# Linear attention by padded values with a per-head column of ones, and the window band zeroed by GpSimd instead of TensorE

## The chip, the cores and the metric

The kernel runs on the eight cores of one Trainium2 chip. Each pair of cores works on one of four sequences: both cores of a pair compute the first layer for the whole sequence, and each computes the second layer for its own half of the query rows. The metric is the device time of the slowest core in microseconds. The program is launched once and no core waits for another.

## The reference, cut to what matters

One sequence is x of 1024 rows and 128 columns. Layer 0 normalises it and feeds two attentions of 16 heads with 8 columns each:

```python
def _swa(xn, ...):       # window attention, W = 128
    scores = einsum('bhnre,bhnse->bhnrs', qb, kc) / sqrt(E)
    band = (s >= r + 1) & (s <= r + W)        # s over two blocks of keys
    scores = where(mask, scores, -1e30); attn = softmax(scores)
    out = einsum('bhnrs,bhnse->bhnre', attn, vc); return out @ Wp + bp
def _linattn(xn, ...):   # chunks of 128 rows, state S (8 x 8), z (8) per head
    A = einsum('bhce,bhde->bhcd', qi, ki) * tril
    num = einsum('bhce,bhef->bhcf', qi, S) + einsum('bhcd,bhdf->bhcf', A, vi)
    den = einsum('bhce,bhe->bhc', qi, z) + A.sum(-1)
    o = num / (den[..., None] + 1e-06)
    S = S + einsum('bhce,bhcf->bhef', ki, vi); z = z + ki.sum(2)
x1 = x + (attn_out + ssm_out) @ Wo + bo ; x1 = x1 + mlp(ln(x1))
```

A ternary-weight gated unit (hidden width 512, with its own normalisation) follows from the same normalised input, and then layer 1, a causal attention of 16 heads with 64 columns and a feed-forward part with FP4 quantisation.

## The kernel before, in words

Each engine has its own queue in an order written by hand, and the queues meet at semaphores. PSUM is four pairs of banks; the table `JOBS` says which pair a wide product fills and which engine drains it. A function `turn` issues unread products: matmuls of a constant tile whose result nobody reads.

**The window attention** has 32 units, `NU`: eight blocks of 128 query rows (`n`) times four groups of four heads (`u`). TensorE's loop runs over k. In step k it computes the scores of unit k (`unit_scores`), from which VectorE takes row maxima (`unit_max`, L1005 to L1011: a copy under mask and a maximum), then the transposed scores of unit k - 7 less the maxima (`unit_keys`), then the values of unit k - 9 (`unit_values`). Scores and keys share a ring of three PSUM pairs. With `MASK_ON_PE` true `unit_keys` ends with two products that add -1e30 outside the band. ScalarE takes the exponential of the unit into one of four buffers `pt` (L689) and later empties the block's sums (`evac_num`, L674). The values `vaug` are padded: nine columns per head, the ninth being one, so the product gives numerators and denominators at once. Every fourth unit VectorE splits the maxima into two parts (`split_max`, L1023) and TensorE transposes them. Six unread products are issued per step while k is below 9. Between its units VectorE works on the linear attention (`beside_window`): the prefix sums of the states, a scan over the keys and its product with the queries.

Ahead of the loop TensorE fills the job `kv` (the state increments), VectorE masks it (L979), and then TensorE issues fifty unread products with waits for the first small copies of `qst` and `kst`, which SyncE issues (L430).

**The linear attention** follows. GpSimd makes four masked copies of a chunk's queries (`mask_queries`, L536). Per chunk TensorE computes the scores of the 16 heads in four banks of 128x512; VectorE multiplies each by the triangular mask into `am` (L1065); TensorE multiplies with the values `val`, which gives for each head all heads' columns; VectorE picks the right quarter by a product with a mask (L1047), sums it (L1071), adds the part from the state (L1074) and multiplies by the reciprocal of the denominator (L1091, L1076). The products of the ternary unit (`wfc`) and their Gelu (L707) lie in between, two per chunk. Denominators (`den`) and the part from the states (`inter`) are two wide jobs ahead of the loop. `divide` (L1032 to L1039) divides the window attention's sums, which TensorE transposed at L1410. VectorE normalises the hidden rows (L1104, L1110) near the end of the loop, with a power by GpSimd (L487). Then come `attT`, `sumT`, the hidden transposes and `mixed`.

## Time and profile before

| | us |
|---|---|
| median of 3 runs | 514.23 |
| lowest and highest | 512.56, 520.31 |
| the profiled execution | 514.21 |
| its span on the slowest core | 512.4 |
| busy: TensorE matmuls, VectorE, ScalarE, GpSimd | 415.1, 304.6, 231.5, 188.1 |

The profile is one execution, read on its slowest core. A span runs from the first to the last instruction. PE is TensorE, DVE VectorE, ACT ScalarE, POOL GpSimd, SP SyncE. The granted clock is TensorE's, as a share of its full speed. Matmuls of 32-bit type are recorded as more than one piece.

### The profile page before, as it was taken

To read this page: it belongs to the slowest core of one execution; us is meant where nothing else is said; L and a number is where in the kernel's file an instruction comes from. 1 tells how busy PE (TensorE), PEld (TensorE's weight loads), DVE (VectorE), ACT (ScalarE), POOL (GpSimd) and SP (SyncE) were. 2 spreads that over 40 slices of the span, in tenths; PEclk is the share of its full clock that TensorE was granted. 3 is DMA by queue.
4 is the path that set the end of the run, shared out by engine and by line. 5 is a ranking of instruction groups with operands and counts; after the bars stand their busy time and mean duration, and the time that the engine had idled before them with its cause. 6 is when DMAs were issued, how large, how long until landed. Compare 5 with 4: busy or idle time off the path is not lost.

```text
span 512.4 us, 7601 instructions; the slowest of 8 cores (501.4 to 512.4 us)
## 1 busy us (share of the span) xinstructions
PE 415.1 (81%) x3027; PEld 300.2 (59%) x3027; DVE 304.6 (59%) x519; ACT 231.5 (45%) x414; POOL 188.1 (37%) x124
## 2 busy tenths in 40 slices
PE   0397898999996544588765879998998899999985
PEld 0266665666661110157464558886786778778875
DVE  3344677346247667738763376665666657766653
ACT  1260033345543122043511456765767776755663
POOL 6582000000002000117958980593000994797000
PEclk9999977569999865678995799999999999999999
DMA  7013400000055000000000000000000000000000
GB/s 210 22 35 94 121 1 1 1 2 3 2 146 103 0 0 0 0 2 0 1 1 1 0 0 2 1 0 1 0 3 1 0 1 1 1 1 1 0 2 20
DMA packets 6130, 10.02 MB, mean 20 GB/s; under 512 B 1296, under 2 KB 4432, under 8 KB 5712
## 3 DMA queue, kind: packets, MB, share of 16 engines
q1 hardware_dynamic: 5520, 8.34, 6.3%
q10 hardware_dynamic: 576, 1.20, 0.8%
q8 instruction: 24, 0.39, 0.3%
q14 instruction: 10, 0.08, 0.1%
HBM read 6.13 MB, written 0.26 MB: 12 GB/s over the span
## 4 chain that ended last, share of the span: by engine, by line
PE 57%; DVE 22%; ACT 7%; issue 6%; POOL 6%; DMA 2%; DVEq 0%; ACTq 0%; POOLq 0%
PE pair L1226 48%; PE pair L1568 5%; DVE probs L1065 2%; DVE pair L1010 2%; DMA xs<-x 2%; ACT probs L760 2%; POOL fp_w L601 1%; DVE red L1071 1%; DVE wmax L1011 1%; POOL st L487 1%; DVE tmp L878 1%; PE pair L1578 1%; ACT L760 1%; PE pair L1253 1%; ACT pt_hi L768 1%
## 5 line engine op out<-in xcount | busy, mean ns | idle before, releaser
L1168 DVE TENSOR_TENSOR pt_lo<-pair,pt_hi 128x512 fp32r<-128x512 f32 x80 | 53.8, 689 | 41.1 <-ACT pt_hi L768 41.1
L768 ACT ACTIVATE pt_hi<-pair 128x512 fp32r<-128x512 f32 x80 | 46.1, 596 | 50.7 <-PE pair L1568 50.7
L1151 DVE TENSOR_REDUCE nm<-pair 128x1 f32<-128x1024 f32 (+1 forms) x64 | 52.3, 816 | 12.1 <-PE pair L1226 12.1
L760 ACT ACTIVATE probs<-pair,nm 128x1024 f32<-128x1024 f32 (+1 forms) x64 | 50.7, 793 | 8.5 <-DVE nm L1151 8.4
L1226 PE MATMUL pair<-pt_hi,vhl 128*128 128x256 f32 (+2 forms) x128 | 49.6, 404 | 2.6 <-DVE pt_lo L1168 2.6
L1226 PE MATMUL pair<-x_hi,y_hi 128*128 128x512 f32 x96 | 41.5, 433 | 9.9 <-DVE y_lo L1145 5.5
L536 POOL TENSOR_TENSOR x<-work,cst 128x512 f32<-128x512 f32 x3 | 3.1, 1039 | 119.6 <-PE pair L1226 116.1
L1568 PE MATMUL pair<-cst,probs 128*128 128x128 f32 x320 | 45.4, 272 | 0.9 <-DVE hh L1188 0.9
L689 ACT ACTIVATE probs<-pair 128x1024 f32<-128x1024 f32 x28 | 28.7, 1025 | 38.4 <-PE pair L1226 38.4
L601 POOL TENSOR_SCALAR fp_w<-fp_a 128x704 f32<-128x704 f32 (+2 forms) x20 | 43.2, 2160 | 1.8
L585 POOL TENSOR_TENSOR fp_a<-fp_a,qsc 128x704 f32<-128x704 f32 (+2 forms) x4 | 5.9, 1486 | 96.8 <-DVE qsc L902 55.0
L1226 PE MATMUL pair<-pt_lo,vhl 128*128 128x256 f32 (+2 forms) x128 | 40.6, 323 | 0.0
L1568 PEld LDWEIGHTS pair<-cst,probs 128*128 128x128 f32 x320 | 37.7, 140 | 2.2 <-issue 1.1
L1226 PE MATMUL pair<-x_hi,y_lo 128*128 128x512 f32 x96 | 34.7, 362 | 0.0
L1226 PE MATMUL pair<-x_lo,y_hi 128*128 128x512 f32 x96 | 34.6, 360 | 0.0
L1010 DVE COPY_PREDICATED pair<-cst,pair 128x512 f32<-128x512 int32 x28 | 19.4, 691 | 24.7 <-issue 24.7
L1226 PEld LDWEIGHTS pair<-pt_hi,vhl 128*128 128x128 f32 x128 | 24.4, 191 | 8.2 <-DVE pt_lo L1168 4.3
L1065 DVE TENSOR_TENSOR probs<-pair,cst 128x512 f32<-128x512 f32 x32 | 20.8, 672 | 13.0 <-PE pair L1226 13.0
L1226 PEld LDWEIGHTS pair<-x_hi,y_hi 128*128 128x128 f32 x96 | 18.4, 191 | 15.5 <-ACT probs L760 5.4
L1226 PEld LDWEIGHTS pair<-pt_lo,vhl 128*128 128x128 f32 x128 | 24.3, 190 | 4.0 <-issue 3.3
L1226 PE MATMUL pair<-negm,ones_r 32*128 32x256 f32 (+1 forms) x128 | 26.0, 400 | 0.2 <-DVE wmax L1011 0.2
L1226 PE MATMUL pair<-qst,kst 32*128 32x128 f32 x240 | 24.2, 277 | 0.0
(268 smaller groups left out, 970.4 us busy)
## 6 DMA issues: line engine op xcount, KB each, us to landing
wts<-wtab SPq DMA_DIRECT2D x1, 1216.0 KB, 13.8
hw<-head_w SPq DMA_DIRECT2D x1, 1024.0 KB, 6.7
wo<-wo_t SPq DMA_DIRECT2D x2, 512.0 KB, 11.9
qst<-q_hi SPq DMA_DIRECT2D x8, 96.0 KB, 2.3
kst<-k_hi SPq DMA_DIRECT2D x8, 96.0 KB, 2.3
cst<-ctab ACTq DMA_DIRECT2D x1, 523.0 KB, 9.3
xs<-x SPq DMA_DIRECT2D x1, 512.0 KB, 7.8
wv<-wv_t SPq DMA_DIRECT2D x1, 512.0 KB, 9.0
```

Source lines behind the costliest of these rows:

```text
L487: pool.tensor_tensor(dst, src, mhalf[:, :], ALU.pow).then_inc(rstd_out.sem, 1)
L585: flink(pool.tensor_tensor(b3(fa_), b3(fa_), scale(1), ALU.mult))
L601: flink(pool.tensor_scalar((fz0 if n == 3 else fz1)[:, 0:size], fa_, op, None, ALU.is_gt))
L689: act.activation(p[:, :, :, :].rearrange("p a h q -> p (a h q)"), S.rearrange("p a h q -> p (a h q)"), ACT.Exp, scale=WIN_SCALE)\
L760: act.activation(pb[i % 2][:, P_AT[j]:P_AT[j] + WIDTH[j]], scores_of(j), ACT.Exp, bias=nm1[:, i % 2, j:j + 1], accum_out=dn1[:, i % 2, j:j ...
L768: act.activation(pt_hi[n % NPT][:, P:5 * P], t_bank(p, g), ACT.Copy).then_inc(t_hi, 1)
L1010: link(dve.copy_predicated(S[:, :, P:2 * P], bcm(cst[:, C_JGT:C_JGT + P].bitcast(I32), 4), before))
L1065: dve.tensor_tensor(am[s % 8][:, :, :], bank(s % 4).rearrange("p (j r) -> p j r", j=GH), bcm(cst[:, C_KLE:C_KLE + P], GH), ALU.mult).then_ ...
L1151: dve.tensor_reduce(nm1[:, i % 2, j:j + 1], scores_of(j), X, ALU.max, negate=True).then_inc(s_max, 1)
L1168: dve.tensor_tensor(pt_lo[n % NPT][:, P:5 * P], t_bank(p, g), pt_hi[n % NPT][:, P:5 * P], ALU.subtract).then_inc(t_lo, 1)
L1226: return pe.matmul(o, lhsT, rhs, start=start, stop=stop, **kw)
L1568: ins = pe.transpose(t_bank(p, g)[:, at:at + P], pb[p % 2][:, P_AT[j] + kb * P:P_AT[j] + (kb + 1) * P], ident)
```

## The change

The band is no longer added by TensorE. GpSimd zeroes the exponentials outside it with a select per half of a unit, between the exponential and the values. Unread products are issued six per step through the fifteenth step and one per step after that, up to step 38; they were six per step for nine steps.

The linear attention uses the form of the window attention. The values get a ninth column of one per head (`val`), are copied by ScalarE into four zero-padded arrays `vlin`, and numerators and denominators come out of one set of products of 128 columns. The state of each chunk is one product of 128x144 and is added up by VectorE inside the loop; its part is accumulated in the same PSUM bank. Three of a chunk's four score banks are masked by VectorE, the fourth is copied by ScalarE and zeroed by GpSimd. ScalarE empties the result; at the end it is transposed, divided by VectorE and transposed back. The jobs `kv`, `den` and `inter`, the scan, and the picking and summing go away. The normalisation of the hidden rows moves behind the divisions; their squares are spread over the last chunks on ScalarE.

```diff
-     ("den", "v", 2), ("inter", "a", 3),
-     ("attT", "a", 1), ("sumT", "a", 0), ("fT_0", "a", 1), ("mixed", "v", 2), ("fT_1", "a", 3), ("fT_2", "a", 0), ("fT_3", "a", 1),
+     ("ktok", "a", 0),
+     ("attT", "a", 2), ("linT", "a", 3), ("sumT", "a", 0), ("fT_0", "a", 1), ("mixed", "v", 2), ("fT_1", "a", 3), ("fT_2", "a", 0), ("fT_3", "a", 1),
      ("ffn", "a", 3), ("hT", "a", 2)]
...
 NSET = 5
-MASK_ON_PE = True
+MASK_ON_PE = False
...
+            vlin = [w.rearrange("p (t a c) -> p t a c", t=T, a=4) for w in (z0, z1, z2, z3)]
+            ltok = xaT[:, :].rearrange("p (t a c) -> p t a c", t=T, a=4)
+            lnum = [w.rearrange("p (t k c) -> p t k c", t=T // 2, k=2) for w in (kaT, interT)]
             num = sb0("num", [P, T, 2, C])
...
                 drained(pool, b, "xaT")
...
+                    for u in (2 - 2 * k, 3 - 2 * k):
+                        pool.memset(vlin[u][:, :, :, :], 0.0).then_inc(vlin_zero, 1)
                 def mask_queries(n):
...
                             .then_inc(win_cut.sem, 1)
-                for n in range(3, T):
-                    mask_queries(n)
+                for n in range(T):
+                    pool.wait_ge(*lin_copy(b, n + 1))
+                    a = am[(4 * n + 3) % 8]
+                    pool.affine_select(a, a, pattern=[[0, GH], [1, P]], base=0, channel_multiplier=-1,
+                                       compare_op=ALU.is_ge, fill=zero_reg).then_inc(lin_zeroed.sem, 1)
+                    if n + 3 < T:
+                        mask_queries(n + 3)
...
+                act.wait_ge(vlin_zero, 4)
+                drained(act, b, "v1")
+                for u in range(4):
+                    act.activation(vlin[u][:, :, :, V_AT[u]:V_AT[u] + E0 + 1], val[:, :, u::4, :], ACT.Copy)\
+                       .then_inc(vlin_set, 1)
...
-                for t in range(T):
-                    act.wait_ge(*fc_full(b, t + 1))
-                    act.activation(hid[:, t, :], bank(4 + t % 2), ACT.Gelu, accum_out=hst[:, 0, t:t + 1])\
-                       .then_inc(fc_gelu.sem, 1)
-                act.wait_ge(*hid_mean(b, 1))
-                for t in range(T):
-                    ins = act.activation(h_sq[t], hid[:, t, :], ACT.Square, bias=hst[:, 1, t:t + 1],
-                                         accum_out=hst[:, 2, t:t + 1])
-                ins.then_inc(hid_sq.sem, 1)
+                for n in range(T + 1):
+                    if n < T:
+                        act.wait_ge(*lin_a(b, 4 * n + 4))
+                        if n >= 2:
+                            act.wait_ge(*lin_pv(b, n - 1))
+                        act.activation(am[(4 * n + 3) % 8].rearrange("p j r -> p (j r)"), bank(3), ACT.Copy)\
+                           .then_inc(lin_copy.sem, 1)
+                    for t in range(2 * n, min(2 * n + 2, T)):
+                        act.wait_ge(*fc_full(b, t + 1))
+                        act.activation(hid[:, t, :], bank(4 + t % 2), ACT.Gelu, accum_out=hst[:, 0, t:t + 1])\
+                           .then_inc(fc_gelu.sem, 1)
+                    m = n - 1
+                    if m >= 0:
...
-                    dve.tensor_tensor(val[:, 4 * k:4 * k + 4, :], m[:, :, C:2 * C],
-                                      bcm(row[:, R_BV + C:R_BV + 2 * C], 4), ALU.add).then_inc(by_v.sem, 1)
-                full("kv")
-                dve.tensor_tensor(tmp[:, 0:T - 1, :], jtiles("kv")[:, 0:T - 1, :],
-                                  bcm(cst[:, C_BLK:C_BLK + P], T - 1), ALU.mult).then_inc(by_v.sem, 1)
-                def beside_window(s):
-                    if s == 5:
...
-                def lin_extract(n):
-                    at = slice(n * P, (n + 1) * P)
-                    dve.wait_ge(*lin_pv(b, 4 * n + 4))
-                    link(dve.tensor_reduce(red[:, :], pick(n), X, ALU.add))
-                    src = red
-                    if n:
-                        link(dve.tensor_tensor(red2[:, :], red[:, :], interT[:, at], ALU.add))
-                        src = red2
-                    dve.tensor_tensor(linT[:, at], src[:, :], rdenT[:, at], ALU.mult).then_inc(lin_out.sem, 1)
...
+                    dve.tensor_scalar(rdn[:, ts, :, 0:3], dens, 1e-6, None, ALU.add)
+                    link(dve.tensor_scalar(rdn[:, ts, :, 3], m[:, :, C + 8::32], 1e-6, None, ALU.add))
+                    link(dve.reciprocal(rdn[:, ts, :, :], rdn[:, ts, :, :]))
...
+                        ins = dve.tensor_tensor(
+                            ltok[:, ts, :, E0 * u:E0 * u + E0],
+                            m[:, :, at:at + C].rearrange("p t (a c) -> p t a c", a=4)[:, :, :, V_AT[u]:V_AT[u] + E0],
+                            rdn[:, ts, :, u].unsqueeze(3).broadcast_to([P, 4, 4, E0]), ALU.mult)
+                    ins.then_inc(lin_tok.sem, 1)
...
+                def add_state(n):
+                    dve.wait_ge(*kv_full(b, n + 1))
+                    kv = bank(6 + n % 2)[:, 2 * C:2 * C + H0 * (E0 + 1)].rearrange("p (h e) -> p h e", e=E0 + 1)
+                    own_head = cst[:, C_BLK:C_BLK + P:E0].unsqueeze(2).broadcast_to([P, H0, E0 + 1])
+                    if n == 0:
+                        dve.tensor_tensor(state[:, 0, :].rearrange("p (h e) -> p h e", e=E0 + 1), kv, own_head, ALU.mult)\
...
+                    dve.wait_ge(*state_step(b, n))
+                    link(dve.tensor_tensor(kv_in[:, :, :], kv, own_head, ALU.mult))
+                    dve.tensor_tensor(state[:, n, :], state[:, n - 1, :], kv_in[:, :, :].rearrange("p h e -> p (h e)"),
+                                      ALU.add).then_inc(state_step.sem, 1)
+                for n in range(T):
+                    for g in range(3):
+                        dve.wait_ge(*lin_a(b, 4 * n + g + 1))
+                        if n >= 2:
+                            dve.wait_ge(*lin_pv(b, n - 1))
+                        dve.tensor_tensor(am[(4 * n + g) % 8], bank(g).rearrange("p (j r) -> p j r", j=GH),
+                                          bcm(cst[:, C_KLE:C_KLE + P], GH), ALU.mult).then_inc(lin_am.sem, 1)
+                    if n == 0:
+                        for h in range(2):
+                            divide(h)
+                    if n < T - 1:
+                        add_state(n)
+                    if n == 4:
                         dve.wait_ge(*fc_gelu(b, T))
                         dve.tensor_scalar(hst[:, 1, :], hst[:, 0, :], -1.0 / FF, None, ALU.mult)\
...
-                    if s == 14:
+                    if n == 5:
...
+                divide_linear(0)
+                divide_linear(1)
+                dve.wait_ge(*hid_sq(b, 1))
...
+                dve.wait_ge(*rstd_out(b, 3))
+                for t in range(T):
+                    dve.tensor_scalar(hid[:, t, :], hid[:, t, :], hst[:, 1, t:t + 1], hst[:, 4, t:t + 1],
+                                      ALU.add, ALU.mult).then_inc(hid_norm.sem, 1)
...
-                begin("kv")
-                turn(16, jflat("kv")[:, 0:2 * P])
-                drained(pe, b, "ktok")
...
-                for n in range(T - 1):
-                    ins = mm(jtiles("kv")[:, n, :], ktok[:, n, :], val[:, n, :])
-                end(ins)
-                drained(pe, b, "kv")
...
-                    if k < LAG + 2:
-                        turn(6, bank(6)[:, 2 * P:4 * P], start=False)
...
+                    if k < LAG:
+                        turn(6, bank(6)[:, 0:2 * P])
+                    elif k < NU + LAG:
+                        turn(1 if k >= LAG + 8 else 6, bank(6 + (k - LAG) // 4 % 2)[:, 2 * P:4 * P], start=False)
...
-                pe.wait_ge(*feat(b, 3))
-                wide("den", cst[:, C_BLK:C_BLK + P], z2)
...
-                begin("inter")
-                pe.wait_ge(*state_step(b, T - 2))
-                for n in range(1, T):
-                    ins = mm(jtiles("inter")[:, n, :], state[:, n, :], qf[:, n * P:(n + 1) * P])
...
+                def linear_scores(n):
+                    pe.wait_ge(*qfm_ready(b, n + 1))
+                    if n:
+                        pe.wait_ge(*lin_am(b, 3 * n))
+                        pe.wait_ge(*lin_copy(b, n))
+                    for g in range(4):
+                        rows = slice(32 * g, 32 * g + 32)
+                        mm(bank(g), kf[rows, n * P:(n + 1) * P],
+                           qfm[n % 3][rows, :, :].rearrange("p j r -> p (j r)")).then_inc(lin_a.sem, 1)
...
+                def chunk_state(n):
+                    if n < 2:
+                        pe.wait_ge(*att_tok(b, 2))
+                    else:
+                        pe.wait_ge(*lin_num(b, n - 1))
+                    if n == 0:
+                        pe.wait_ge(val_one, 1)
+                        drained(pe, b, "ktok")
+                    mm(bank(6 + n % 2)[:, 2 * C:2 * C + H0 * (E0 + 1)], ktok[:, n, :],
...
+                def linear_values(n):
+                    pe.wait_ge(*lin_am(b, 3 * n + 3))
+                    pe.wait_ge(*lin_zeroed(b, n + 1))
+                    if n == 0:
+                        pe.wait_ge(vlin_set, 4)
+                    if n < T - 1:
+                        pe.wait_ge(*state_step(b, n + 1))
+                    if n >= 2:
+                        pe.wait_ge(*lin_num(b, n - 1))
+                    first = True
+                    for u in range(4):
+                        at = C if u == 3 else 0
+                        for g in range(4):
+                            ins = mm(bank(6 + n % 2)[32 * g:32 * g + 32, at:at + C], vlin[u][:, n, g, :],
+                                     am[(4 * n + g) % 8][:, u, :], start=(u == 0), skip_group_check=True)
+                    if n:
+                        for at, lo, w in ((0, 0, 27), (C, 27, 9)):
+                            for g in range(4):
+                                s = 36 * g + lo
+                                ins = mm(bank(6 + n % 2)[32 * g:32 * g + w, at:at + C], state[:, n - 1, s:s + w],
+                                         qf[:, n * P:(n + 1) * P], start=False, skip_group_check=True)
+                    ins.then_inc(lin_pv.sem, 1)
...
+                linear_scores(0)
+                pe.wait_ge(*num_in(b, 4))
+                token_major(2, [num[:, n, :, :] for n in range(4)]).then_inc(num_tr.sem, 1)
+                pe.wait_ge(*num_in(b, 8))
+                token_major(3, [num[:, n, :, :] for n in range(4, 8)]).then_inc(num_tr.sem, 1)
                 for n in range(T + 1):
...
+                    if 0 < n < T:
+                        linear_scores(n)
                     for t in range(2 * n, min(2 * n + 2, T)):
...
+                        hidden(t)
+                    if n < T - 1:
+                        chunk_state(n)
+                    if n:
+                        linear_values(n - 1)
...
+                pe.wait_ge(*fc_gelu(b, T))
...
+                pe.wait_ge(*lin_am(b, 3 * T))
+                pe.wait_ge(*lin_copy(b, T))
+                pe.wait_ge(*lin_num(b, 4))
+                token_major(0, [lnum[0][:, n, :, :] for n in range(4)]).then_inc(lin_tr.sem, 1)
+                pe.wait_ge(*lin_num(b, 8))
+                token_major(1, [lnum[1][:, n, :, :] for n in range(4)]).then_inc(lin_tr.sem, 1)
+                begin("linT")
+                for t in range(T):
+                    if t % 4 == 0:
+                        pe.wait_ge(*lin_tok(b, t // 4 + 1))
+                    ins = pe.transpose(jtiles("linT")[:, t, :], ltok[:, t, :, :].rearrange("p a c -> p (a c)"), ident)
+                end(ins)
...
+                drained(pe, b, "linT")
+                for a in range(2):
+                    at = slice(a * 512, (a + 1) * 512)
+                    ins = mm(jflat("sumT")[:, at], wts[:, W_OS:W_OS + C], linT[:, at], start=False)
```

## Rows read from the trace of the kernel before

**Rows 1.** Spans of the cores: span, mean granted clock.

```profile
core 3: 512.4 us, clock 0.898
core 4: 501.4 us, clock 0.925
```

**Rows 2.** Busy time by stretch, core 3: PE, PEld, DVE, ACT, POOL, clock, DMA, GB/s.

```profile
82.00:110.00 28.00, 27.97 (x276) 17.93 (x280) 12.65 (x29) 9.72 (x12) 0.00 (x0) 0.53 0.01 1
110.00:146.80 36.80, 36.70 (x607) 24.44 (x599) 14.76 (x36) 20.20 (x25) 0.00 (x0) 0.99 0.01 2
146.80:228.80 82.00, 49.72 (x225) 18.83 (x222) 54.96 (x108) 18.23 (x42) 6.85 (x6) 0.75 0.16 39
```

**Rows 3.** Chain of waits, window stage: start us, us, what.

```profile
94.81 13.87 PE pair L1226 x128
...
118.46 8.05 PE pair L1226 x128
...
126.95 7.97 PE pair L1226 x124
```

**Rows 4.** Timeline, 42 to 64 us: start us, us, engine, line, operation.

```profile
42.24 2.44 SPq L430 DMA_DIRECT2D kst<-k_lo  x4
...
42.94 0.67 DVE L976 TENSOR_TENSOR val<-pair,row 128x512 f32<-128x512 f32 x1
...
48.34 5.63 PE L1226 MATMUL pair<-spin 128*128 128x256 bf16 x50 [1.19 <-DVE tmp L979]
...
57.22 2.45 SPq L430 DMA_DIRECT2D kst<-k_lo  x4
```

**Rows 5.** DMA issues: queue, operation, count, size of each, us to landing.

```profile
kst<-k_lo SPq DMA_DIRECT2D x4, 32.0 KB, 1.9
```

**Rows 6.** Timeline of TensorE, one unit at the upper level.

```profile
119.97 0.60 PE L1226 MATMUL pair<-band_b,ident_b 128*128 128x512 bf16 x2
120.51 0.64 PE L1226 MATMUL pair<-probs,work 128*32 128x128 f32 x16
```

**Rows 7.** Groups of VectorE, window stage: xcount | busy us, mean ns | idle before.

```profile
L1011 DVE TENSOR_REDUCE wmax<-pair 128x4 f32<-128x512 f32 x32 | 22.1, 691 | 1.1
```

**Rows 8.** Groups of GpSimd, whole span, columns as in rows 7.

```profile
L601 POOL TENSOR_SCALAR fp_w<-fp_a 128x512 f32<-128x512 f32 x5 | 7.4, 1489 | 0.4
...
L589 POOL TENSOR_SCALAR fp_y<-fp_a 128x1120 f32<-128x1120 f32 x1 | 4.1, 4104 | 0.1
...
L536 POOL TENSOR_TENSOR s<-work,cst 128x512 f32<-128x512 f32 x3 | 3.1, 1040 | 14.9 <-PE pair L1226 14.9
...
L479 POOL MEMSET probs<- 128x512 f32 x1 | 0.5, 524 | 0.0
```

**Rows 9.** Groups of VectorE, 146.8 to 228.8 us.

```profile
L1065 DVE TENSOR_TENSOR probs<-pair,cst 128x512 f32<-128x512 f32 x32 | 20.8, 672 | 13.0 <-PE pair L1226 13.0
L1071 DVE TENSOR_REDUCE red<-probs 128x128 f32<-128x512 f32 x8 | 8.2, 1021 | 0.3
```

**Rows 10.** Timeline, 146 to 168 us.

```profile
146.77 1.97 PE L1410 MATMUL pair<-cst,num 128*128 128x128 f32 x16
...
148.68 1.14 DVE L1039 TENSOR_TENSOR tmp<-pair,rdn 128x64 f32<-128x64 f32 x8
...
163.55 1.14 PE L1226 MATMUL pair<-gate,work 32*128 32x512 f32 x8 [2.96 <-DVE probs L1065]
...
164.62 1.98 PE L1226 MATMUL pair<-wts,xnT 128*128 128x512 f32 x4
```

**Rows 11.** Timeline, 205 to 226 us.

```profile
205.32 1.66 POOL L487 TENSOR_TENSOR hst<-hst,mhalf 128x8 f32<-128x8 f32 x1 [19.66 <-DVE hst L1104]
...
208.67 0.54 DVE L1110 TENSOR_SCALAR big<-big,hst 128x512 f32<-128x512 f32 x1
...
225.44 1.12 ACT L724 ACTIVATE sumT<-pair,bsum 128x1024 f32<-128x1024 f32 x1 [5.50 <-PE pair L1226]
```

**Rows 12.** Timeline of VectorE, 234 to 239 us.

```profile
234.47 3.77 DVE L878 TENSOR_TENSOR tmp<-sumT 128x1024 f32<-128x1024 f32 x1
```

More of the change, by code:

```diff
@@ L722, in _ @@
                 act.activation(winT, jflat("attT"), ACT.Copy).then_inc(by_a.sem, 1)
+                full("linT")
+                act.activation(linT[:, :], jflat("linT"), ACT.Copy).then_inc(by_a.sem, 1)
                 full("sumT")
@@ L1078, in _, with divide_linear @@
-                full("den")
-                dve.tensor_scalar(z1[:, :], jflat("den"), 1e-6, None, ALU.add).then_inc(by_v.sem, 1)
-                for s in range(4 * T + 4):
-                    if s < 4 * T:
-                        lin_evac(s)
-                    if s == 9:
-                        drained(dve, b, "inter")
-                    if s % 4 == 1 and s // 4 < T:
-                        at = slice(s // 4 * P, (s // 4 + 1) * P)
-                        if s == 1:
-                            drained(dve, b, "den")
-                        own[0] += 1
-                        dve.reciprocal(rdenT[:, at], z1[:, at]).then_inc(v_own, 1)
-                    if s >= 6 and s % 4 == 2 and s // 4 - 1 < T:
-                        lin_extract(s // 4 - 1)
-                    if s == 18:
+                def divide_linear(h):
+                    dve.wait_ge(*lin_tr(b, h + 1))
+                    m = flat(h).rearrange("p (t c) -> p t c", t=4)
+                    ts = slice(4 * h, 4 * h + 4)
+                    dens = m[:, :, 0:C].rearrange("p t (a c) -> p t a c", a=4)[:, :, :, 8:27:9]
+                    dve.tensor_scalar(rdn[:, ts, :, 0:3], dens, 1e-6, None, ALU.add)
[8 more added lines that the diff above has]
+                    ins.then_inc(lin_tok.sem, 1)
@@ new lines, in _, with token_major @@
+                    if k < LAG:
+                        turn(6, bank(6)[:, 0:2 * P])
+                    elif k < NU + LAG:
+                        turn(1 if k >= LAG + 8 else 6, bank(6 + (k - LAG) // 4 % 2)[:, 2 * P:4 * P], start=False)
+                for i in range(NU - 3, NU):
+                    pe.wait_ge(*win_exp(b, i + 1))
+                def token_major(at, blocks):
+                    for n, w in enumerate(blocks):
+                        for k in range(2):
+                            ins = pe.transpose(flat(at)[:, (2 * n + k) * C:(2 * n + k + 1) * C], w[:, k, :], ident)
+                    return ins
@@ new lines, in linear_values @@
+                def linear_values(n):
[8 more added lines that the diff above has]
+                    first = True
+                    for u in range(4):
+                        at = C if u == 3 else 0
+                        for g in range(4):
[8 more added lines that the diff above has]
+                    ins.then_inc(lin_pv.sem, 1)
@@ L1463, in _ @@
                     at = slice(a * 512, (a + 1) * 512)
[L1464 to L1466 removed]
+                    mm(jflat("sumT")[:, at], wts[:, W_PA:W_PA + C], winT[:, at], stop=False)
+                drained(pe, b, "linT")
+                for a in range(2):
+                    at = slice(a * 512, (a + 1) * 512)
+                    ins = mm(jflat("sumT")[:, at], wts[:, W_OS:W_OS + C], linT[:, at], start=False)
                 end(ins)
```

145 lines of the change are left out of this document (48 added, 97 removed).

## The prediction

> **What bounds the kernel now.** I read the spans of the cores first, then busy time by stage, then the chain of waits, then single operations. The slowest core needs 512.4 us, the fastest 501.4, and the granted clock goes with it, 0.898 against 0.925 [rows 1]. The profiled execution took 514.21 us; the median of the runs shown is 514.23, so the sum below stands on the median too.
>
> The diff touches the window attention (53.9 to 146.8 us) and the linear attention up to the point where `mixed` is full (228.8) [rows 2]. In the window stage TensorE is busy all the time from 82 us on, first at a granted clock of 0.53 (the lower level, 1.2 GHz, most of the time), then at 0.99. The reader is to see in the chain that one piece of 128 recorded products takes 13.87 us at the lower level and 8.05 at the upper, and that four units (quarters of a block of 128 rows) lie between 118.46 and 126.95 us, 2.12 us each [rows 3]. In the linear stage no engine is full: VectorE is busy 55.0 of 82.0 us and TensorE 49.7, at clock 0.75 [rows 2]. They wait for each other.
>
> **Start of the window stage.** The `kv` job goes, with its sixteen unread products, its seven products and the mask on VectorE that the rest waits for. The last addition of `v1` is done at 43.6; TensorE's fifty unread products start at 48.34 and take 5.63 us. The last small copy of the stack is issued by 44.7 us [rows 4] and lands 1.9 us later [rows 5], so it does not hold them: after the change they run from 43.7 to 49.3, and the stage starts 4.6 us earlier. Unit 8 needs the large copies, whose last issue ends at 59.67 us [rows 4], landed by 62, about when unit 8 comes up. GpSimd gains four memsets of 128x1024 here (about 1 us each, twice the row of 128x512) and a column of ones, ScalarE four small copies; both engines are idle until the first exponential. I cost them at nothing; without that cover it would be 6 us.
>
> **TensorE and VectorE per unit.** The two band products go, 0.54 us from start to start at the upper level [rows 6]. A unit then costs 2.12 - 0.54 = 1.58 us, 1.7 with one unread product (5.63 / 50 = 0.113 us) and 2.26 with six, which holds for eight units. Ahead of the first transposes VectorE sets the pace, so unread products there cost nothing: per unit it has a maximum of 0.69 us [rows 7] and a masked copy of the same size. It also loses the state sums, a scan and a product. Its own pace becomes 2 x 0.69 plus a split of the maxima per block, 1.6 us, and 1.75 with the wait for scores.
>
> **GpSimd per unit.** It zeroes both halves of the exponentials, 128x512 each, in 28 units and one half in four: 60 selects, and the values of a unit wait for them. No row shows such a select. Nearest rows [rows 8]: a memset of that size 0.52 us (no input), a product 1.04 us (two inputs), a compare with a constant 1.49 us, and a compare of 128x1120 that took 4.10, which is 1.87 us for 512. So the bounds are 0.52 and 1.87, far apart. A select has one input and one output, which puts its traffic between memset and product, and its arithmetic is a compare; between the memset and the plain compare lies about 1.0, and I take the product's 1.04. The first exponential is ready at 62.0 us (49.3, seven units at 1.38, the first maxima, keys and exponential). Then 4 x 1.1 + 56 x 1.07 + three query masks of 1.04 = 67.4 us, and the last values 0.7: the window ends at 130.2 instead of 146.8, 16.6 us earlier. GpSimd sets the pace, 2.15 us a unit against TensorE's 1.7. Behind a late select stand only the values of that unit and, four units on, the next exponential in its buffer.
>
> By a rule of the Trainium skill (GPSIMD Engine Reference, Performance pitfalls for Q7 kernels) a compare-and-select body takes 1.03 to 2.03 cycles an element, an estimate of 0.44 to 0.87 us here; the sum would be that of the first rival.
>
> **The linear stage.** Per chunk VectorE loses one of four evacuations (0.67), a product with the group mask of the same size, its reduction (1.02) [rows 9], two small steps and a reciprocal; it gains two steps of 128x144. Three evacuations and the state are left, 2.6 us. ScalarE takes over the fourth evacuation and one of 128x256, GpSimd one select; both have room. TensorE: scores 1.14, two hidden products 1.98 [rows 10], chunk state 0.3, values 0.64 as a unit's are [rows 6], state values 0.35: 4.4 us in the first four chunks, 2.4 after. In time, from the window's end W: scores and transposes (16 in 1.97 us), then two divisions of 1.9 each on VectorE (eight small products of 1.14 in all, and reciprocals) ahead of the hidden products, so the scores of chunk 1 begin at W + 8. Three TensorE-bound chunks bring W + 21. Four chunks then go by scores and three evacuations, 1.14 + 0.14 + 3 x 0.67 = 3.3 each, 13.2, plus the FP4 scales on VectorE (a maximum over 128x1024 and four small steps, 2.5 estimated from the sizes) and the last values: W + 37, and 1 more at the lower clock level, which is likely as TensorE idles like today: W + 38.
>
> Late next is a new serial tail: `attT` and the second half of the transposes at the lower level (2.0 each), its division (2.2), then the deviation of the hidden rows on VectorE and GpSimd (0.2, a power of 1.66, 8 x 0.53 and gaps, 6.5) [rows 11], hidden transposes and `mixed` (2.0 each). The path over `linT` and `sumT` (transposes, two copies of 1.1, products of 2.0) is shorter and lies beside it. Sum: 38 + 4 + 2.2 + 6.5 + 4 = 54.7, less 1.7 because `attT` overlaps the last copy: W + 53. Today it is W + 82. Gain 29 us, uncertain by 4 either way.
>
> **Sum.** 514.2 - 16.6 - 29 = 468.6 us. The rest of the kernel is left as it is.
>
> **Rivals.**
> *Cheap select.* At 0.8 us or less TensorE and VectorE set the pace. Unit 7 comes up at 60.4; 8 x 2.26 + 17 x 1.75 + 12 (keys and values only) end the window at 120.3, ten less: 459 us. For: the memset. Against: no GpSimd operation with an input of this size is under 1.04.
> *Select as dear as the compare.* At 1.49 us: 62 + 4 x 1.5 + 56 x 1.52 + 3.8 = 157, so +10 - 29: 495 us. For: the compare is the nearest arithmetic.
> *Slower.* The place is the select between exponential and values. At 1.87 us the window ends at 62 + 7.5 + 56 x 1.9 + 3.8 = 180, so +33 - 29: 518 us. It decides from 1.83 us a select on, where the window loses what the linear stage gains; 2% slower comes at about 2.0. Against: that row is a step of twice the size, run beside a busy VectorE.
> *Clock.* GpSimd's pace leaves TensorE idle for a fifth. Today the level fell near 82 us and came back only near 110, though the engine was busy throughout [rows 2]. A unit at the lower level is 3.65 - 0.93 + 0.2 = 2.9 us (by 13.87 / 8.05), 0.75 over GpSimd's pace: 7 us for ten units and some 8 in the TensorE-bound chunks, 484 us. Against: the unread products go on to the end, and the fastest core shows the higher mean.
> *Port.* A VectorE product of two SBUF tensors begun within GpSimd's 4.10 us compare took 3.77 us [rows 12]. The two small split steps of a block now meet a GpSimd that is nearly always busy; if each waits for two selects, VectorE's unit becomes 1.43 + 1.05 = 2.5, +10 us: 479. Against: the long steps read PSUM, and a wait for one select fits under 2.15. By the Trainium skill (SBUF — State Buffer, two separate sides) the shared pair of ports is an exclusive lock for a whole instruction; the trace agrees with its 3.77 us.
>
> **How the numbers follow.** Chances: forecast 0.48, cheap select 0.20, dear select 0.12, clock 0.08, port 0.04, slower 0.08. Predicted 469. The range 450 to 497 takes in the cheap select with the linear stage better than summed, and the dear select; the slow one is left out. Faster by over 2% (under 504; 2% is about what runs of this kernel can tell) 0.92; of the last rival half lies within 2% and half beyond, 0.04 each.
>
> **What would show it.** Selects near 1.0 us and GpSimd busy from 62 to 130 us: the pace. Exponentials released by TensorE every 1.7 us instead: the cheap case. Unit 0's scores at 49.3: the start. Scores of chunks 1 to 7 spaced by 4.4, then 3.3 us, and `mixed` full 53 us after the last values: the linear stage. Wrong would be: the lower clock level for 20 us in the window stage, split steps of over 1 us, or selects above 1.5 us.

## The result

The changed kernel takes 475.41 us in the median of ten runs (473.05 to 494.08), against 513.71 for the kernel before in the same series (512.29 to 520.31): a ratio of 0.925, with a 95% interval of 0.923 to 0.928. 469 was predicted, with a range of 450 to 497. The total lies close to the forecast; what happens in the window stage is not what the forecast says. Medians and ranges here take in all runs; ratios leave out the runs in which one die was over 1% slower than the other at a lower clock, or which lay over 1.5% above the fastest of their kernel.

The profiled execution took 475.26 us. Spans of the cores, with the mean granted clock:

```profile
core 1: 473.0 us, clock 0.929
...
core 3: 460.1 us, clock 0.963
```

Core 1 is the slowest, core 3 the fastest; they differ by the clock, as before [rows 1]. I split each span at three points: the first scores of the window stage, the start of the last copy of `num` (where I put the stage's end), and `mixed` full.

| us | before, slowest core (3) | before, core 4, without a long stretch at the lower level | after, core 1 | after, core 3 | forecast |
|---|---|---|---|---|---|
| window stage starts | 53.9 | 52.6 | 47.4 | 48.0 | 49.3 |
| window stage ends | 146.9 | 133.2 | 135.6 | 127.0 | 130.2 |
| from there to `mixed` full | 81.9 | 84.5 | 50.9 | 50.4 | 53 |
| rest of the span | 283.6 | 283.7 | 286.5 | 282.7 | 283.6 |

The window stage itself takes 79 us on core 3 and 80.6 on core 4 of before. So most of its gain is the earlier start; 31 to 34 us come from the linear stage.

**The selects.** The exponentials and the selects behind them, groups on the page of after (busy us, mean ns | idle before, what ended it):

```profile
L712 ACT ACTIVATE probs<-pair 128x1024 f32<-128x1024 f32 x28 | 28.7, 1025 | 29.3 <-PE pair L1239 29.3
...
L561 POOL TENSOR_SCALAR_AFFINE_SELECT probs<-probs 128x512 f32<-128x512 f32 x32 | 20.3, 635 | 27.8 <-ACT probs L709 27.8
...
L559 POOL TENSOR_SCALAR_AFFINE_SELECT probs<-probs 128x512 f32<-128x512 f32 x28 | 17.8, 634 | 26.5 <-ACT probs L712 26.5
```

A select of 128x512 takes 0.635 us, not 1.04, and GpSimd waits for ScalarE, which waits for TensorE. By the Trainium skill (GPSIMD Engine Reference, Performance pitfalls for Q7 kernels) a compare-and-select body takes 1.03 to 2.03 cycles an element, an estimate of 0.44 to 0.87 us; the trace agrees with its 0.635. My own choice from [rows 8] was the wrong one.

**The window stage.** The chain of waits of after (start us, us, what), first core 1, then core 3:

```profile
59.15 0.58 SPq L438
...
59.77 2.33 DMA kst<-k_lo
...
66.86 13.44 PE pair L1239 x107
...
93.17 7.30 PE pair L1239 x128
100.46 0.59 PE pair L1341 x4
```

```profile
59.47 2.27 DMA kst<-k_lo
...
61.88 3.58 PE pair L1239 x26
```

Both pass through a transfer, the last of the large copies into `kst`. Ahead of it the chain is SyncE's queue (SPq), which issues the copies one behind the other, most in 0.58 us. Then four units are one piece and one block of transposed maxima (L1341). At the upper level they cost 7.30 + 0.59 us, 1.97 a unit (before 2.12 [rows 3]). At the lower one core 1's first such piece takes 13.44. Busy time of core 1 by stretch (PE, PEld, DVE, ACT, POOL, granted clock, DMA share, GB/s), then of core 3:

```profile
62.00:87.00 25.00, 24.77 (x212) 16.75 (x213) 10.40 (x25) 7.36 (x10) 6.17 (x11) 0.50 0.00 1
87.00:135.60 48.60, 47.61 (x824) 35.83 (x825) 27.01 (x61) 28.72 (x36) 32.80 (x53) 0.98 0.05 14
```

```profile
49.90:127.50 77.60, 72.76 (x1114) 53.45 (x1112) 47.28 (x108) 37.52 (x48) 39.62 (x63) 0.96 0.11 30
127.50:177.50 50.00, 41.88 (x545) 26.30 (x538) 32.12 (x87) 26.67 (x57) 12.79 (x15) 1.00 0.24 55
```

Core 1 stays at the lower level for 25 us right behind the transfer. GpSimd is busy for 39.6 of 77.6 us on core 3: it isn't the pace. The last row is core 3's linear stage, TensorE busy for 41.9 of 50 us (before 49.7 of 82 [rows 2]).

**What TensorE waits for.** Timeline of core 3 as unit 8 comes up, and of core 1 in a steady unit (start us, us, engine, line, operation):

```profile
59.54 0.69 DVE L1025 TENSOR_REDUCE wmax<-pair 128x4 f32<-128x512 f32 x1
...
61.88 0.58 PE L1239 MATMUL pair<-kst,qst 32*128 32x256 f32 x2 [2.32 <-DMA kst<-k_lo]
```

```profile
101.77 0.39 PE L1239 MATMUL pair<-kst,qst 32*128 32x256 f32 x2
...
103.04 0.69 DVE L1025 TENSOR_REDUCE wmax<-pair 128x4 f32<-128x512 f32 x1
...
103.19 0.28 PE L1239 MATMUL pair<-spin 128*128 128x256 bf16 x1
...
103.41 0.51 PE L1239 MATMUL pair<-kst,qst 32*128 32x256 f32 x4
103.79 0.39 PE L1239 MATMUL pair<-negm,ones_r 32*128 32x256 f32 x2
...
105.42 0.39 PE L1239 MATMUL pair<-kst,qst 32*128 32x256 f32 x2
```

Unit 8 stands for 2.32 us until the copies have landed. About 1.6 us of this are the copies' alone: the keys of the same step also need VectorE's maximum, which ends at 60.23. In the steady unit VectorE's maximum ends at 103.73 and the products of the keys begin at 103.79, 0.38 us behind their scores (103.41). In the units next to it the keys follow their scores at once. So the scores start 1.64 us apart, then 2.01: TensorE runs up against VectorE's masked copy and maximum in every second unit, and with 0.59 us for a block's maxima the mean is the 1.97. The unread product takes 0.22 us from its start to the next one's.

**The linear stage.** Starts of the chunks' scores on core 3, four of the eight (timeline):

```profile
134.11 1.14 PE L1239 MATMUL pair<-s,work 32*128 32x512 f32 x8
138.35 1.14 PE L1239 MATMUL pair<-gate,work 32*128 32x512 f32 x8
...
147.71 1.14 PE L1239 MATMUL pair<-s,work 32*128 32x512 f32 x8
150.85 1.14 PE L1239 MATMUL pair<-gate,work 32*128 32x512 f32 x8
```

Chunk 1 begins 7.1 us after the window's end (forecast 8). The spacings are 4.24, 4.68 and 4.68 (forecast 4.4), then 3.14 and 3.12 (forecast 3.3), and 4.86 where the FP4 scales stand on VectorE. `mixed` is full 50.4 us after the window's end.

### The profile page after: what moved, and what is told of

Same layout as the page of the kernel before. It is cut to its first block, busy times and chain, and to the rows that moved or that the text cites. A ratio compares the mean times of both kernels' runs of the same rounds, so it can differ in the third digit from the quotient of the medians.

```text
span 473.0 us, 8255 instructions; the slowest of 8 cores (460.1 to 473.0 us)
## 1 busy us (share of the span) xinstructions
PE 401.4 (85%) x3317; PEld 307.0 (65%) x3317; DVE 275.9 (58%) x488; ACT 240.6 (51%) x434; POOL 233.9 (49%) x197
## 4 chain that ended last, share of the span: by engine, by line
PE 55%; POOL 13%; DVE 13%; ACT 8%; issue 4%; SPq 4%; DMA 2%; POOLq 0%; DVEq 0%; ACTq 0%
PE pair L1239 47%; PE pair L1617 4%; SPq L438 4%; POOL fp_w L618 4%; POOL fp_y L616 2%; DMA xs<-x 2%; ACT probs L795 2%; POOL st L495 1%; DVE tmp L913 1%; POOL fp_z L612 1%; DVE probs L1102 1%; PE pair L1266 1%; ACT L795 1%; PE pair L1341 1%; PE pair L1627 1%
## 5 line engine op out<-in xcount | busy, mean ns | idle before, releaser
L561 POOL TENSOR_SCALAR_AFFINE_SELECT probs<-probs 128x512 f32<-128x512 f32 x32 | 20.3, 635 | 27.8 <-ACT probs L709 27.8
L1239 PE MATMUL pair<-spin 128*128 128x256 bf16 x180 | 31.5, 311 | 0.9 <-DVE val L1011 0.9
L559 POOL TENSOR_SCALAR_AFFINE_SELECT probs<-probs 128x512 f32<-128x512 f32 x28 | 17.8, 634 | 26.5 <-ACT probs L712 26.5
L1102 DVE TENSOR_TENSOR probs<-pair,cst 128x512 f32<-128x512 f32 x24 | 15.1, 684 | 21.1 <-PE pair L1239 21.1
```

What stands on the lines that cost most here:

```text
L561: pool.affine_select(p[:, :, 1, :], p[:, :, 1, :], pattern=[[0, 4], [1, P]], base=0, channel_multiplier=-1, compare_op=ALU.is_ge, fill=zer ...
L1102: dve.tensor_tensor(am[(4 * n + g) % 8], bank(g).rearrange("p (j r) -> p j r", j=GH), bcm(cst[:, C_KLE:C_KLE + P], GH), ALU.mult).then_inc ...
L1239: return pe.matmul(o, lhsT, rhs, start=start, stop=stop, **kw)
```

## The experiments

Theory A, formed from these rows: the unit is set by TensorE together with VectorE's maximum; the selects are hidden; the rest of the loss against the cheap-select rival (459) is the wait for the large copies and the lower level behind it. Each run also shows what one part of the change is worth alone. Ratios are to the kernel before, timed beside them.

**Bands back on TensorE (e1_band_on_pe).** In after:

```diff
-MASK_ON_PE = False
+MASK_ON_PE = True
```

> The changed kernel with the band back on TensorE (two products per unit) and no select in the window stage. Theory A, TensorE paces the window stage at 1.97 us a unit and the selects of 0.635 us lie beside it: the two products add 0.54 us a unit, the stage grows by some 15 to 17 us and the kernel comes to 488 to 493 us. Theory B, the way exponential, two selects, values sets the pace: without the selects the units go at about 2.1 us as in the kernel before, +4 us, about 480 us. Either way the linear stage stays at 50 to 53 us.

Measured: 481.45 us, ratio 0.936 (0.930 to 0.942), 6 us more than the change. The chain of its slowest core:

```profile
93.82 8.71 PE pair L1239 x132
102.53 0.44 PE pair L1341 x4
```

A unit is 2.29 us, 0.32 more than without the bands, not the 0.54 of start-to-start time in [rows 6]: part of the band products stood in time in which TensorE now waits. 2.29 less the 2.12 of before leaves 0.17 us for the one unread product, where 0.113 was taken from fifty in a row and the timeline above shows 0.22. By its time the run fits theory B (about 480) and not A (488 to 493), since A counted 0.54; e6 below speaks against B's mechanism.

**The select alone (e2_before_select).** In before, and nothing else:

```diff
-MASK_ON_PE = True
+MASK_ON_PE = False
```

> The kernel before with the band zeroed by GpSimd and nothing else changed. Theory A: each unit loses 0.54 us on TensorE, 17 us in all, less what VectorE's scan and state steps hold up in the first ten units: 498 to 502 us. Rival: TensorE with less work falls to the lower clock level more often and the gain is eaten: 508 to 515 us. The linear stage stays at 82 to 86 us.

Measured: 525.46 us, ratio 1.022 (1.017 to 1.027): slower than before, by about 2%. The chain of core 1 in the window stage, and its busy time in a stretch:

```profile
99.99 10.00 PE pair L1226 x120
109.99 1.04 PE pair L1336 x4
```

```profile
75.00:149.00 74.00, 73.08 (x861) 56.60 (x859) 31.18 (x70) 32.96 (x40) 38.75 (x57) 0.50 0.04 12
```

TensorE is busy for 73.1 of 74 us and yet has the lower level throughout; a unit is 2.76 us. On the eight cores the level falls between 60 and 80 us and does not come back in the stage. The rival had named the fall (508 to 515 us), but not that it lasts; theory A did not have it.

**The unread products as before (e5_unread_as_before).** In after:

```diff
-                    elif k < NU + LAG:
-                        turn(1 if k >= LAG + 8 else 6, bank(...)[:, 2 * P:4 * P], start=False)
+                    elif k < LAG + 2:
+                        turn(6, bank(...)[:, 2 * P:4 * P], start=False)
```

> The changed kernel with the unread products ended after the ninth step, as in the kernel before. Theory A: the 128x256 unread product of each unit is what keeps the upper clock level once the band products are gone; without it TensorE stays at the lower level through the stage as in e2 (2.76 us a unit): the stage takes 98 us in place of 79 to 88, the kernel 485 to 492 us. Theory B: the level in e2 fell for the longer waits of the old code (scan, state steps), which are gone here: the level holds and the kernel gains 0.2 us a unit, 465 to 470 us.

Measured: 490.67 us, ratio 0.955 (0.949 to 0.961). Busy time of core 1:

```profile
60.00:146.00 86.00, 84.58 (x966) 65.30 (x970) 35.39 (x86) 37.24 (x45) 39.12 (x62) 0.50 0.03 8
```

A unit is again 2.76. Six of the eight cores are at 0.50 from 65 us at the latest to the end of the stage, the other two (3 and 6) from 75 us. So the unread products behind the ninth step are worth 15 us: where the band products are gone, the upper level does not last without them. What the single ones from the sixteenth step on add to the six per step before them was not tried alone.

**Select and unread products, linear attention as before (e8_before_select_unread).** In before:

```diff
-MASK_ON_PE = True
+MASK_ON_PE = False
...
-                    if k < LAG + 2:
-                        turn(6, bank(6)[:, 2 * P:4 * P], start=False)
...
+                    if k < NU + LAG:
+                        turn(1 if k >= LAG + 8 else 6, bank(6 + max(k - LAG, 0) // 4 % 2)[:, 2 * P:4 * P], start=False)
```

> The kernel before with the select on GpSimd and with the unread products of the change (six per step up to the fifteenth, then one), its linear attention as it was. Theory A: the clock holds as in the changed kernel, units at 1.97 us, so the window stage comes to 80 to 84 us in place of 93 on the slowest core, the linear stage stays at 82 to 86 us: 503 to 508 us. Rival: without the start 4.6 us earlier and with the scan's pause the level falls as in e2: 515 us or more.

Measured: 509.48 us (504.79 to 527.81), ratio 0.988 (0.979 to 0.996), between the two forecasts. Four units take 7.29 + 0.59 us on its cores at the upper level, as in the change. In the profiled execution, which took 527.81, cores 3 and 4 fall to the lower level near 83 us and keep it to the end of the stage, which takes 105.0 us there and 77.2 to 82.3 on the others. Chain of core 3:

```profile
92.00 11.31 PE pair L1226 x124
```

So one unread product per unit does not hold the level in every execution. By the ratio the window's part of the change is worth about 1% alone; the other 6%, by difference, come with the padded values: the linear stage and the earlier start.

**No band at all (e6_no_band_at_all).** In after; the kernel leaves out the band, so that the exponentials outside it are counted too.

```diff
-                    if not MASK_ON_PE:
+                    if False:
...
-                        pe.wait_ge(*win_cut(b, i + 1))
+                    pe.wait_ge(*win_exp(b, i + 1))
```

> The changed kernel with the window's band left out altogether: no select in the window stage and no product for it, the values wait for the exponential alone (the window attention then also counts the entries outside the band). Theory A: GpSimd costs nothing, a unit stays at 1.97 us at the upper level, 473 to 477 us. Theory B: the values wait for the selects by some 0.2 us a unit: 1.75 us a unit, 467 to 470 us. If the clock falls without those waits or with them, the per-unit time is read at the upper level only.

Measured: 475.14 us (471.46 to 504.01), ratio 0.922 (0.914 to 0.929), the change's own time. The unit is the same to the hundredth (chain of core 0):

```profile
82.56 7.30 PE pair L1239 x127
89.86 0.58 PE pair L1341 x4
```

In the steady units the selects cost nothing; GpSimd is not the pace. They do cost 1.2 us at the end of the stage, where the last unit's two selects stand in the chain of after between the exponential and the values (core 1):

```profile
133.57 0.64 POOL probs L559
134.21 0.60 POOL probs L561
```

On the slowest core of its run the stage takes 87.0 us in e6 and 88.2 in after. The run also shows a wait in the other direction. VectorE's small split step (L1038) takes 0.19 us in before and in e6, and 0.41 to 0.46 in the mean of a core in after (cores 1 and 3), up to 0.65 where a select of GpSimd is under way.

**Every select twice (e3_selects_twice).** In after, behind the two selects of a unit, the same two once more (the first from unit 4 on), and a wait for them:

```diff
+                        pool.affine_select(p[:, :, 1, :], p[:, :, 1, :], pattern=[[0, 4], [1, P]], base=0,
+                                           channel_multiplier=-1, compare_op=ALU.is_ge, fill=zero_reg)\
+                            .then_inc(twice, 1)
+                        pool.wait_ge(twice, i + 1 + max(0, i - 3))
```

> Every select of the window stage is done twice (the second changes nothing), with a wait between the pairs: about 2.65 us of GpSimd per unit. Theory A (TensorE paces at 1.97, GpSimd has 0.7 us of slack): GpSimd becomes the pace, 28 x 0.7 = 20 us less what is idle early, so 488 to 493 us. If the selects were already the pace, a doubling would add 28 x 1.3 = 36 us: 510 us. If neither, no change.

Measured: 499.18 us, ratio 0.972. The chain of core 1:

```profile
69.68 0.63 POOL probs L560
70.31 0.60 POOL probs L563
70.97 0.63 POOL probs L568
71.60 0.59 POOL probs L570
72.19 0.59 POOL probs L560
...
93.79 11.31 PE pair L1248 x122
105.10 1.04 PE pair L1350 x4
```

Four selects are the pace at 2.5 us a unit, as the forecast had thought of two at 1.04. Then, between 85 and 100 us on the eight cores, the level falls, and TensorE at 3.09 us a unit is the bound. This is the clock rival of the prediction, seen in a kernel in which GpSimd does set the pace: 0.59 us a unit on top of the 0.5 of the pace. Theory A had the pace (488 to 493 us) and not the level.

**The large copies over two queues (e4_copies_two_queues).** In after, the twelve copies of `kst`'s last three quarters go from SyncE's queue to ScalarE's:

```diff
+                for src, piece in ((k_hi, 0), (k_hi, 1), (k_lo, 2)):
+                    for g in range(4):
+                        act.dma_start(kst[piece:P:4, g, 2 * P:L].bitcast(F32),
+                                      src[32 * g:32 * g + 32, 2 * P:L].bitcast(F32)).then_inc(stack_in, 16)
```

> Half of the large copies of the stack (the twelve into kst) are issued by ScalarE, idle at that time, instead of SyncE, so all have landed near 55 us instead of 62. Theory A: the wait of unit 8 (2.3 us) goes, and with it the fall to the lower level that two cores do not leave for 25 us; the slowest core gains 2 us from the wait and up to 10 from the clock: 462 to 468 us. Rival: the level falls at that place for another reason (little work per unit ahead of the transposes): 472 to 475 us.

Measured: 466.05 us (465.07 to 467.36), ratio 0.906 (0.902 to 0.911), 9 us below the change. On no core does the lower level stay beyond 10 us in the window stage, which ends at 121 to 127 us. The chain of core 0, and busy time of core 1:

```profile
79.18 7.29 PE pair L1248 x127
86.47 0.59 PE pair L1350 x4
```

```profile
60.00:120.00 60.00, 59.53 (x995) 44.92 (x993) 38.23 (x87) 35.23 (x45) 37.66 (x61) 1.00 0.01 2
```

The unit is unchanged. What went is the wait for the copies on every core and, on the slowest cores, the stretch at the lower level behind it. Theory A of this run holds.

**One unread product from the seventh step (e7_one_unread).** In the kernel of e4:

```diff
-                        turn(1 if k >= LAG + 8 else 6, ...)
+                        turn(1, ...)
```

> e4 (large copies from two queues) with one unread product per step instead of six in steps 7 to 14. At 0.11 to 0.17 us each these forty take 5 to 6 us where TensorE is busy. Theory A (they were there to bridge the wait for the copies, which e4 took away): 460 to 462 us. Rival: in those steps VectorE's masked copy and maximum leave TensorE idle often enough that the level falls without them: 470 us or more.

Measured: 499.41 us, ratio 0.969, 33 us above e4. Busy time of core 1, then its chain:

```profile
60.00:150.00 90.00, 89.74 (x942) 65.10 (x942) 35.69 (x87) 36.22 (x44) 38.00 (x61) 0.51 0.01 1
```

```profile
86.64 11.31 PE pair L1248 x122
97.95 1.04 PE pair L1350 x4
```

The level falls, as the rival said. Its reason, an idle TensorE, is not shown: from 60 us on core 1 is busy for 89.74 of 90 us. In e4, with six in each of the first eight steps behind the first transposes, the level stays at 1.00 or is back there by 65 us and holds to the end; with one, it is at 0.50 from 70 us at the latest to the end of the stage. At that level an unread product costs 3.09 - 2.76 = 0.33 us.

**Two unread products in the steady part (e11_two_unread).** In the kernel of e4, `turn(2 if k >= LAG + 8 else 6, ...)`.

> e4 with two unread products per step after the fifteenth in place of one. At the lower level one costs 0.33 us (3.09 against 2.76 us a unit, e7 and e5), so about 0.17 at the upper: a steady unit goes from 1.97 to 2.14 us, 24 units make 4 us: 469 to 471 us. If they lie in TensorE's waits for VectorE they cost nothing: 466 us. If one per unit is too few to hold the level in some executions, the spread of the times gets narrower.

Measured: 467.92 us, ratio 0.911 (0.908 to 0.914), between the two forecasts. Four units take 7.51 + 0.59 us: 0.05 a unit for a product that takes 0.17 to 0.22. That the rest lies in TensorE's wait for VectorE is argued, not shown. The spread of the times (466.32 to 469.42) is not narrower than in e4.

**No masked copy (e9_no_masked_copy).** In the kernel of e4, VectorE's masked copy ahead of the maximum is left out:

```diff
-                    link(dve.copy_predicated(S[:, :, P:2 * P], bcm(cst[:, C_JGT:C_JGT + P].bitcast(I32), 4), before))
```

> e4 without VectorE's masked copy in the window stage: the number subtracted before the exponential is then the maximum over a unit's own 128 keys, before the mask, in place of the maximum over its band (the softmax is the same as long as nothing overflows). VectorE per unit falls from 1.4 to 0.7 us. Theory A, a unit's keys wait for the maximum of the unit before by 0.2 us in the mean: the steady unit falls from 1.97 to about 1.75 us, and the seven units ahead of the first transposes are no longer paced by VectorE, 3 to 4 us: 457 to 460 us. Theory B, TensorE's own work makes the 1.97: the steady units stay, only the start gains: 462 us. Third: less time between units lets the copies be late again, a wait at unit 8 and the lower level for part of the stage: 468 us or more.

Measured: ratio 0.897 (0.895 to 0.899), about 461 us, from two runs. The median of all six is 472.14 (460.69 to 495.7). In the profiled one cores 2 and 3 had a clock of 0.81 and took 466 and 469 us, the others 449 to 455. Core 1:

```profile
75.78 6.55 PE pair L1247 x124
82.34 0.59 PE pair L1349 x4
```

A unit is 1.79 us instead of 1.97: VectorE's 0.69 us of masked copy stood in TensorE's way with 0.18, the mean of 0.37 in every second unit. By its time alone (461) the run lies between theory A (457 to 460) and B (462); the unit decides for A. The remaining 1.79 is above the 1.7 of the forecast by about what the unread product was set too low: 1.58 + 0.22 is 1.80.

**The change once more (e10_change_again).**

> The changed kernel as it is, beside e9 and e11 on the same chip: 473 to 477 us by both theories. It gives the distance of e4's line to the change on one chip, and how often a core keeps the lower level for 25 us.

Measured: 475.28 us, ratio 0.924 (0.920 to 0.928). Another core (4) was the slowest, with the lower level from 62 to 83 us and a span of 472.6; the seven others took 456 to 469. Over the three profiles with the copies on one queue and no bands (after, e6, e10) four of 24 cores hold the lower level for 20 us or more behind the wait, and they are the slowest of their runs; over e4 and e11 none of 16. The four are those that waited longest for the copies: 3.30 and 4.14 us (after, cores 1 and 4), 3.39 (e6, core 2) and 3.65 (e10, core 4). The other twenty waited 3.02 us or less, or not at all. The longest of the four, on core 4 of after:

```profile
61.92 0.58 PE L1239 MATMUL pair<-kst,qst 32*128 32x256 f32 x2 [4.14 <-DMA kst<-k_lo]
```

Which core it hits changes from run to run.

## Why the prediction was right or wrong

**Start of the window stage: right.** 46.2 to 49.9 us on the eight cores, 49.3 forecast. In the mean of the eight it comes 4.65 us earlier than before (48.0 against 52.6); 4.6 was forecast.

**The select: wrong, a mis-sized term.** 0.635 us instead of 1.04. I took the nearest row by traffic, the product with two inputs; the memset (0.52) was nearer. By the prediction's own account this is the cheap-select case, to which I gave 0.20 and 459 us.

**GpSimd as the pace: wrong.** It falls with the select. e6 shows that only the 1.2 us at the stage's end are left of it. "Selects near 1.0 us and GpSimd busy from 62 to 130" is refuted; "exponentials released by TensorE" is what the page shows, every 1.97 us instead of 1.7.

**TensorE's unit: mis-sized.** 1.58 + 0.113 was forecast. The bands give back 0.32 (e1), not 0.54, since the subtraction leaves TensorE waiting for VectorE's maximum (e9: 0.18 of it), and the unread product costs 0.17 to 0.22. The prediction had named VectorE's own pace, 1.6 to 1.75, but took the larger of two paces where TensorE waits for VectorE in every second unit.

**The copies: wrong, costed at nothing.** "Landed by 62, about when unit 8 comes up": on cores 3 and 1 they landed at 61.7 and 62.1, but TensorE had come to unit 8 at 59.6 and 58.9. The earlier start had used up their cover. The price is the wait (2.32 us on core 3, 3.30 on core 1) and, on the slowest cores, the clock: 9 us of the kernel's time in all by e4.

**The clock rival: right as to the level, wrong as to the cause.** It put the lower level down to GpSimd's pace. Its sign, the lower level for 20 us in the window stage, came on cores 1 and 4. In the change it comes behind the wait for the copies; its other condition, the unread products, decides whether the level holds afterwards (e5, e7), though not in every execution (e8). That the wait itself brings the level down is not fully shown: the four longest waits of 24 go with the four long stretches, and e4 takes away both together, but before had a long one (0.53 from 82 to 110 us [rows 2]) without such a wait.

**The port rival: its wait is there, its price is not.** The sign, split steps of over 1 us, did not come. The step waits for part of one select and not for two (0.65 us at most instead of 0.19). The steady unit of e6, where the step takes 0.19, is the same, so this wait costs nothing.

**The linear stage: right but for a term of 1 us.** 50.4 to 52.6 us against 53, and its spacing to within 0.3 us, but for the chunk with the FP4 scales (4.86 us against 3.3 + 2.5). The 1 us for the lower level did not come on core 3, which has 1.00 in the stage.

**The rest: missed by 3 us.** It was to stay at 283.6 and takes 286.4 to 287.5 on six of the eight cores. On core 1 of after sixteen products take 9.49 us instead of 7.15 (chain of before, core 3, then of after, and the stretches in which they lie):

```profile
245.21 7.15 PE pair L1226 x16
```

```profile
203.27 9.49 PE pair L1239 x16
```

```profile
201.50:206.50 5.00, 3.71 (x7) 1.58 (x6) 4.96 (x2) 2.49 (x2) 4.83 (x3) 0.50 0.00 0
206.50:211.50 5.00, 5.00 (x11) 2.19 (x10) 4.57 (x2) 2.65 (x3) 4.92 (x2) 0.85 0.00 0
```

They begin at the lower level there. On core 0 the same sixteen take 7.15 and the rest takes 286.4 all the same: it stands at 0.50 from 248 to 253 us, where core 3, with 282.7, has 1.00. Why the level is lost in these places and was not before was not tried.

**The sum.** On the slowest core, against the forecast of 466.8 for its span: start -1.9, window stage 88.2 instead of 80.9, +7.3; linear -2.1; rest +2.9: 473.0. The +7.3 is made of -1.8, for core 3's window stage is 79.1 even with the wait in it, and +9.1, which core 1 needs more than core 3 and most of which goes with its 25 us at the lower level. A select priced too high had left room for a wait and a clock that were not priced. With the select right and all else as forecast, the sum would have been 459, 16 us off; the total owes its nearness to that cancelling, which is luck.

## What to carry to other kernels

A part that starts earlier uses up the cover of whatever it reads: compare landing times with the new time of need to the microsecond, not with "about when". Work taken from the busiest engine pays only down to the next wait in the loop, here 0.32 of 0.54 us, and may go together with TensorE's clock level: without the bands and the unread products it was at 0.50 (e2, e5). Look for what the engine does between the useful products before removing it. For an operation that no row shows, let a stated figure of the Trainium skill weigh against a guess between far-apart rows.

The best version that keeps the maximum over the band is the change with the large copies over two queues: 466.05 us, ratio 0.906. Without the masked copy (e9, about 461 us) the result is the same only as long as no exponential overflows.

## What the runs showed of the hardware

TensorE can be busy by the record in 99% of a stretch and have the lower level in all of it: 89.7 of 90 us at 0.51 (e7), 73.1 of 74 at 0.50 (e2), with small products and at most one unread one per unit. With six unread ones in each of eight steps (e4) the same work ran at 1.00, and with the two band products as well (e1) at 1.00 from 85 us on. In e2, e5 and e7 every core stood at 0.50 from 80 us to the end of the stage; in the change the two slowest got it back after 20 to 25 us. The forty extra products of e4, against e7, decide over 33 us.

A select of 128x512 took 0.635 us on GpSimd (after), where a compare with a constant of the same size takes 1.49 and a product 1.04 [rows 8]. A VectorE step of 128x16 with two inputs in SBUF took 0.19 us with GpSimd idle (e6) and up to 0.65 beside the selects (after). In e9 two cores of one die stood at a granted clock of 0.81 from 50 to 105 us, a value between the two levels, while the two others of that die stood at 1.00.
